# Expert outputs of the mixture's last two groups go round four PSUM banks

## The diff under test

For g = 2 and g = 3, pairs 2 and 3 of a tile go to the two banks of `turn` instead of sharing those of `expert` with pairs 0 and 1. TensorE's waits follow: a pair waits for the pair four before it, except in the first tile of group 2, where pairs 0 and 1 keep the former wait and pairs 2 and 3 have none.

```diff
+            def pair_bank(g, k):
+
+                return expert[:, k % 2] if g < 2 or k < 2 else turn[:, k % 2]
...
-                        ins = dve.scalar_tensor_tensor(acc[:, n % 2], expert[:, k % 2, j * D:(j + 1) * D],
+                        ins = dve.scalar_tensor_tensor(acc[:, n % 2], pair_bank(g, k)[:, j * D:(j + 1) * D],
                                                        gates[:, g % 2, i, e:e + 1], acc[:, n % 2], ALU.mult, ALU.add)
...
                     for k in pairs:
-                        if 4 * n + k >= 2:
-                            pe.wait_ge(s["acc_step"], 2 * (4 * n + k - 1))
+                        if g < 2 or (g, i) == (2, 0):
+                            if 4 * n + k >= 2 and not (g == 2 and k >= 2):
+                                pe.wait_ge(s["acc_step"], 2 * (4 * n + k - 1))
+                        else:
+                            pe.wait_ge(s["acc_step"], 2 * (4 * n + k - 3))
                         for j in range(2):
                             e = 2 * k + j
-                            mm = pe.matmul(expert[:, k % 2, j * D:(j + 1) * D], act_t[g % 2][:, e, toks], w2[:, e, :],
+                            mm = pe.matmul(pair_bank(g, k)[:, j * D:(j + 1) * D], act_t[g % 2][:, e, toks], w2[:, e, :],
                                            start=True, stop=True)
```

## The computation

```python
logits = xf @ gate_w
top_logits, top_idx = jax.lax.top_k(logits, 2)
top_gates = jax.nn.softmax(top_logits, axis=-1)
gates = jnp.sum(jax.nn.one_hot(top_idx, 8) * top_gates[..., None], axis=1)
h = gelu(jnp.einsum('nd,edh->neh', xf, w1) + b1)        # 8 experts, width 128
out_e = jnp.einsum('neh,ehd->ned', h, w2) + b2
routed = jnp.einsum('ne,ned->nd', gates, out_e)
shared = gelu(xf @ shared_w1 + shared_b1) @ shared_w2 + shared_b2
x = x + gb * (routed + shared)
```

## Baseline

| | before |
|---|---|
| median of 3 runs (range) | 1020.46 us (1020.2 to 1021.85) |
| profiled execution: time / span | 1021.04 us / 1019.1 us |
| TensorE busy over the span | 978.2 us (96%) |
| VectorE busy over the span | 676.8 us (66%) |
| 955 to 992 us (about group 2): TensorE / VectorE busy | 35.91 / 19.66 us of 37 |
| 992 us to the end (about group 3): TensorE / VectorE busy | 21.28 / 17.19 us of 27 |
| granted TensorE clock in both stretches | 1.00 |
| gating of group 3 on VectorE | 966.23 to 970.03 us |
| last accumulation block of the kernel | from 1011.35 us, 4.34 us |

### Profiler output for the unedited kernel

The page is one execution under the profiler, slowest core; times in us unless marked ns, Lnnn a source line. Parts: engine busy times, 40 slices in busy tenths (PEclk is TensorE's granted clock), DMA queues, the critical chain, the costliest instruction groups (busy, mean ns, idle before and its releaser), DMA issues. The chain is left out here.

```text
span 1019.1 us, 15660 instructions
## 1 busy us (share of the span) xinstructions
PE 978.2 (96%) x5978; PEld 790.9 (78%) x5978; DVE 676.8 (66%) x1488; ACT 334.1 (33%) x606; POOL 254.6 (25%) x322
## 2 busy tenths in 40 slices
PE   6899999999999999999999999998999999999997
PEld 5688888888888888888877888886666667778875
DVE  6666766667666676666666977774667776476556
ACT  4333334333344333343333331221132233322220
POOL 2222212222123231222221000024244554211111
PEclk9799999999999999999999999999999999999999
DMA  9400000000000000000004000002554440000000
GB/s 295 149 1 1 1 1 1 1 1 1 1 1 1 1 1 1 1 1 1 1 22 139 0 1 1 1 1 43 137 123 95 94 85 21 5 18 11 13 20 21
DMA packets 33051, 33.37 MB, mean 33 GB/s; under 512 B 6857, under 2 KB 26834, under 8 KB 32978
## 3 DMA queue, kind: packets, MB, share of 16 engines
q1 hardware_dynamic: 32978, 32.38, 12.0%
HBM read 23.98 MB, written 8.13 MB: 32 GB/s over the span
## 5 line engine op out<-in xcount | busy, mean ns | idle before, releaser
L411 POOL TENSOR_TENSOR rope_sum<-rope_cos,rope_sin 128x512 f32<-128x512 f32 x80 | 115.3, 1442 | 257.9 <-DVE rope_sin L544 257.9
L449 ACT ACTIVATE rope_exp<-rope_sum 128x512 f32<-128x512 f32 x80 | 50.5, 631 | 206.9 <-POOL rope_sum L411 206.7
L832 PE MATMUL proj<-wo_sb,attn_out_t 128*128 128x256 f32 x512 | 113.3, 379 | 0.7 <-issue 0.7
L832 PEld LDWEIGHTS proj<-wo_sb,attn_out_t 128*128 128x128 f32 x512 | 96.0, 190 | 13.7 <-issue 1.3
L762 PE MATMUL num<-v_ones,score_masked 128*128 128x129 f32 x512 | 99.0, 275 | 1.3 <-DVE attn_out L616 1.3
L763 PE MATMUL num<-state,q_t 128*128 128x129 f32 x512 | 99.0, 275 | 0.0
L2094 DVE SCALAR_TENSOR_TENSOR m_acc<-m_expert,gates,m_acc 128x256 f32<-128x256 f32 x128 | 61.9, 484 | 46.4 <-PE m_expert L2143 39.6
L541 DVE TENSOR_TENSOR rope_cos<-proj,cos_sb 128x512 f32<-128x512 f32 x80 | 55.3, 691 | 54.0 <-PE proj L716 54.0
L762 PEld LDWEIGHTS num<-v_ones,score_masked 128*128 128x128 f32 x512 | 82.1, 191 | 8.4 <-issue 3.1
L716 PE MATMUL proj<-w_hi,a_h_hi 128*128 128x512 f32 x192 | 79.6, 496 | 2.9 <-DVE a_h_lo L529 1.7
L763 PEld LDWEIGHTS num<-state,q_t 128*128 128x128 f32 x512 | 77.7, 192 | 0.0
(11 more groups left out here) (256 smaller groups left out, 1886.3 us busy)
## 6 DMA issues: line engine op xcount, KB each, us to landing
kv_scratch<-t_kv SPq DMA_DIRECT2D x16, 256.0 KB, 2.2
kv_rows<-kv_scratch SPq DMA_DIRECT2D x32, 128.0 KB, 3.7
a_stage<-in_wqkv SPq DMA_DIRECT2D x6, 512.0 KB, 5.3
wo_sb<-in_wo SPq DMA_DIRECT2D x1, 2048.0 KB, 9.6
a_stage<-in_wgu SPq DMA_DIRECT2D x4, 512.0 KB, 9.7
out<-x_sb SPq DMA_DIRECT2D x16, 128.0 KB, 1.7
u_scratch<-u_rows SPq DMA_DIRECT2D x28, 64.0 KB, 2.9
t_u<-u_scratch SPq DMA_DIRECT2D x14, 128.0 KB, 2.1
```

The source lines that it names most:

```text
L411: pool.tensor_tensor(y[:, parity], t1[:, parity], t2[:, parity], ALU.add).then_inc(s["y_done"], 1)
L832: mm = pe.matmul(proj[:, b, 0:D], o_t[:, i, :], wo[:, i, :], start=(i == 0), stop=(i == H - 1))
```

## Forecast, written ahead of the run

With four banks VectorE, about 4.84 us a tile, was to set group 3's pace. Gains of 2.0 us there and 1.1 us in group 2 sum to 3.1 us, from 1020.46 to 1017.4 us, range 1016.4 to 1018.6.

## On the chip

About level: a run takes 0.33% less time than it did.

| | before | after |
|---|---|---|
| median of 20 runs each (range) | 1021.44 us (1018.87 to 1028.21) | 1017.84 us (1015.37 to 1028.44) |
| ratio of the times | | 0.9967, 95% interval 0.9952 to 0.9982 |
| span of the profiled execution | 1019.1 us | 1017.0 us |
| granted TensorE clock, mean | 0.993 | 0.993 |

What follows compares the result with a forecast made beforehand.

Steps and rivals of the forecast that it cites:

- The lock-step in the last group: Group 3, two banks: TensorE stops twice a tile, VectorE idles 0.69 us, period 5.50 us; four banks save 2.0 us.
- Who sets the pace afterwards: Group 3 with four banks: VectorE's about 4.84 us a tile, larger than TensorE's 4.75, was to set the period.
- its term of the sum: Group 3's part of the forecast gain: three periods, 3 x (5.50 - 4.84) = 2.0 us.
- The gating in group 2: Group 2, between tiles 0 and 1: gating of the next group holds two full banks; two spare banks save 1.1 us.
- an undercount taken from the last group: Timeline rows in group 3 show 0.16 us a tile less than the real loss; added to group 2's estimate.
- The two gains add, and nothing later gives them back: Groups 3 and 2: 2.0 + 1.1 = 3.1 us, with all work after group 2 moving up too.
- The way to a slower kernel: Group 3: 32 accumulations each 0.17 us longer beside unpausing TensorE writes, end at 1022.8 us; slower given 0.03.

## Review

### Why the prediction was right, and where a term was off

The main cause, stated outright: in the last two groups (the first tile of the earlier one aside) TensorE no longer waits for VectorE's accumulation of the pair two before, but for that of the pair four before, so it runs ahead through VectorE's busy spells. In the traces this gives 2.24 us in the last group and 1.21 us in the one before it, 3.45 us together; the measured ratio of 0.9967 (0.9952 to 0.9982) makes it 3.4 us. The prediction was 3.1 us less, 1017.4 us; the measured median is 1017.84, and by the ratio the gain is 0.33% where 0.30% was forecast. The two sizes of the gain are the fair comparison: the prediction started from 1020.46 us, the median of three runs, and the same kernel's median over 20 runs is 1021.44.

- **The lock-step in the last group.** The prediction said that two banks hold TensorE back twice a tile and that this makes VectorE idle 0.69 us a tile, each engine stopping for the other in turn. Right: the tile period fell from 5.50 to 4.75 us and the idle time is gone. With the change made in the last group alone, the stretch from the group's first shared matmul to the last accumulation block took 16.68 us instead of 18.92, as with the full change.
- **Who sets the pace afterwards: this step missed.** The prediction said "with four banks the larger, VectorE's, sets the pace", about 4.84 us a tile. The period is 4.75 us and TensorE sets it. VectorE's own pace was mis-sized: it was added up as 4.34 + 0.42 us and two gaps, as if the next tile's first accumulation had to wait for the end of the output-gate multiply. It does not depend on that multiply (in the program it waits only for its pair and for its own tile's shared rows) and starts 0.35 to 0.38 us after the multiply's start, before its 0.42 us are over. In a run of the changed kernel in which two of TensorE's 22 matmul records a tile were left out in the last group, TensorE's tiles started 4.32 us apart and it ran ahead, and the period fell only to 4.70 us, which is VectorE's real pace. Three periods shorter by 0.09 us are 0.27 us, against 2.24 - 3 x (5.50 - 4.84) = 0.26 us by which this group's gain exceeds its term of the sum. The Trainium skill says in "VectorE: DVE Perf Modes", section "The DRAIN you can't avoid", that a next operation that is not held starts earlier than the end of the pipeline flush; the trace agrees for this pair, with a start 0.38 us after that of a multiply of 0.42 us, and 0.35 us where TensorE is ahead.
- **The gating in group 2.** The prediction said that the next group's gating keeps both banks full and costs TensorE 1.1 us once. Right, and 1.21 us in the measurement. With the change made in this group alone, the distance from its first shared matmul to the next group's fell from 34.25 to 33.04 us. With the data in four banks but the old waits, the four tiles' first matmuls are 7.60, 8.69 and 7.54 us apart, and with the deeper waits in this group 7.61, 7.52 and 7.52, so nearly all of it is at the tile behind the gating. The estimate rested on correcting the displayed idle time and block length (0.65 + 0.35 us) by an undercount taken from the last group. The prediction put that at 0.16 us and the sum at 1.1; its own figures give 5.50 - 4.75 - 0.58 = 0.17 and 1.17, nearer to what was measured. The correction was sound: the block started 0.80 us earlier with the change (3.12 us after the first block of its tile instead of 3.92), where the idle time shown was 0.65.
- **The two gains add, and nothing later gives them back.** Right: with the change made in one group alone, each group gained the same 1.21 and 2.24 us as with both, and from the start of the last accumulation block to the end it is 7.75 us before and 7.67 after.
- **The way to a slower kernel**, slower VectorE reads beside ceaseless matmuls: it did not come. The accumulations take 484 ns in the median before and after. And with the pairs spread over four banks but TensorE's waits left as they were, the ratio was 0.9996 (0.9961 to 1.003), and the two stretches (from the first shared matmul of group 2 to that of group 3, and from there to the last accumulation block) took 34.24 and 18.92 us, against 34.25 and 18.92 before. So the place of the data by itself is worth nothing here; the gain comes with the deeper wait, for which the two more banks are needed. The Trainium skill advises in "Perfetto Trace Analysis", section "Matmuls", to rotate independent matmul groups through different PSUM banks so that evacuation overlaps the next matmuls; the full change agrees (2.24 us in the last group), and the run with the old waits shows that the rotation helps through the waits that it allows to be relaxed.

### What to carry to other kernels

Where a producer and a consumer share a ring of buffers, compare their times per round: if both are near the period and each alternates between light and heavy spells, a deeper ring brings the period down to the larger of the two (here 5.50 to 4.75 us, with 4.75 and 4.70). Take that floor from starts, not from durations plus gaps, since operations that don't depend on each other can overlap. Measure a gain of 0.3% as a distance between two events within one trace: here such distances repeated to 0.01 us between executions, while the whole kernel's time spread over 9 us in 20 runs of before (1018.87 to 1028.21) and 13 us in 20 of after (1015.37 to 1028.44).

### What the runs showed of the hardware beyond what was expected

- Consecutive accumulations on VectorE, each behind a semaphore wait for the one before, start 0.54 us apart with records of 0.48 us (four of them last 2.11 us); an accumulation that does not wait for the multiply of 0.42 us ahead of it starts 0.35 us after that one's start, in the run where TensorE is ahead. No run parts the semaphore wait from the dependence.
- The same code ahead of group 2 ended at different times, with that group's first shared matmul at 956.51 us in one execution and 966.49 and 969.18 in others. For the one with 966.49 (the kernel with four banks and the old waits) the trace shows where the time went. VectorE waited 3.08 us for a transfer that came late, and TensorE idled 2.27 us behind it at 763 us, after it had been busy for the whole 2 us slice before. From the slice of 764 to 766 us on, the granted clock fell from 1.00 (2.4 GHz) to 0.50 (1.2 GHz); it was back at 1.00 in the slice of 782 to 784, with TensorE busy all through the slices between. An estimate from these slices: some 16 us at half the clock lose about 8 us, and the group is reached 966.49 - 958.18 = 8.31 us later than in the trace of before. The execution with 969.18 (the one that leaves out the b2 matmul in group 3) shows the same at the same instruction: 3.09 us of waiting for the transfer, 2.29 us of idle TensorE, and then a granted clock of 0.50 from 768 to 786 us with TensorE busy throughout. In the other four traces TensorE idled 0.68 to 0.88 us at that instruction (0.74 before the change) and the clock stayed at 1.00. That the idle time brought the lower clock is argued from these six traces and was not tried by itself. The two rows of the timeline of the first, and the matmul's row of the second and of before:

```profile
765.00 0.29 DVE L1556 TENSOR_TENSOR u_rows<-kv_rows,z_ps 128x128 f32<-128x128 f32 x1 [3.08 <-DMA kv_rows<-kv_scratch]
```

```profile
765.35 0.81 PE L1769 MATMUL g_ps<-u_rows,kv_rows 16*128 16x128 f32 x8 [2.27 <-DVE u_rows L1556]
```

```profile
766.37 0.81 PE L1769 MATMUL g_ps<-u_rows,kv_rows 16*128 16x128 f32 x8 [2.29 <-DVE u_rows L1556]
```

```profile
764.35 0.50 PE L1769 MATMUL g_ps<-u_rows,kv_rows 16*128 16x128 f32 x8 [0.74 <-DVE u_rows L1556]
```

and slices of 2 us of the first trace (us, TensorE, its weight loads, VectorE, ScalarE and GpSimd busy, with the number of instructions; granted clock, DMA share, GB/s):

```profile
760.00:762.00 2.00, 2.00 (x29) 1.44 (x21) 1.47 (x4) 1.41 (x4) 0.83 (x2) 1.00 0.33 79
762.00:764.00 2.00, 1.07 (x10) 0.44 (x10) 0.00 (x0) 1.97 (x7) 1.34 (x2) 1.00 1.08 142
764.00:766.00 2.00, 0.66 (x8) 0.52 (x8) 0.62 (x2) 0.35 (x2) 0.00 (x0) 0.71 0.96 305
766.00:768.00 2.00, 2.00 (x16) 1.36 (x12) 1.02 (x2) 0.00 (x0) 0.00 (x0) 0.50 0.20 60
...
782.00:784.00 2.00, 2.00 (x25) 1.34 (x21) 1.48 (x4) 0.12 (x1) 0.00 (x0) 1.00 0.30 85
```

This lies far ahead of the changed code. Why the transfer came late in those executions was not tried.
